# A vision tower in one kernel: two halves of eight tiles beside 35 frame steps become four groups of four on two lanes beside 131

## The chip, the cores and the metric

The kernel runs on 1 core of one Trainium2 chip. The metric is the device time of one execution in microseconds. It stands at 923.76 us before the change, the median of 3 runs (923.54 to 924.99).

## The reference, cut to what matters

32 sequences of 64 frames make 2,048 tokens of 64 channels. Each frame has 75 vertices with 3 values, and three graph layers turn it into one token:

```python
def _layer(x, A, W, b, g, be, m, v, relu):
    x = jnp.einsum('btvc,co->btvo', x, W)       # 3 -> 128 -> 128 -> 64 channels
    x = jnp.einsum('uv,btvo->btuo', A, x)       # 75 x 75, over a frame's vertices
    x = (x + b - m) * (g * jax.lax.rsqrt(v + EPS)) + be
    return jax.nn.relu(x) if relu else x
...
h = x.mean(axis=2)                              # over the 75 vertices
h = h + attn_block(layernorm(h))
h = h + ffn_block(layernorm(h))
```

`attn_block` has a layer norm, a projection in, a causal convolution of 3 taps, SiLU, a running sum over the sequence, a gate, a projection out, a second layer norm and a GELU layer of 256. `ffn_block` has a root-mean-square norm, attention of 4 heads of 16 (2 for keys and values, rotary, causal) over the 64 frames of a sequence, another such norm, a router that takes the best 2 of 8 experts, and the experts' SiLU layers of 170, computed for all tokens and weighed by the router's gates.

## The kernel before, in words

**Frame steps.** 12 frames make a step, 171 steps (`NSTEP`) make all 2,048 frames. Each step goes through four engines. On TensorE: `layer0` (8 bf16 matmuls, L351), `mix` (the 75 x 75 matrix, 8 fp32 matmuls of two instructions each, L365) and `layer1` (6 matmuls of a high and a low part, L374 to L376). ScalarE does half of the first ReLU (L796), copies the mix's high parts (L792) and does the second ReLU (L808). VectorE does the other half of the first ReLU (L1182), the low parts (L1177) and the sum over a frame's vertices (L1195). GpSimd multiplies the 12 x 75 values by the mean of `A` (L1058) before that sum. TensorE works on `layer0` two steps ahead, `mix` one step ahead, and VectorE's low parts are three ahead of its sums. Every eighth step `gx_sums` (L340) makes the next 96 frames' input, which ScalarE and VectorE split into three bf16 parts (L785, L1108 to L1112); SyncE takes them through DRAM. Of the 171 steps 136 (17 x 8) run in a hardware loop and the last 35 (`REST`) are unrolled.

**Beside the steps.** The 2,048 tokens are 16 tiles of 128. The first 8 tiles (half 0) go through the last graph layer (L442), `attn_block` and the making of queries and keys beside the 35 unrolled steps. What goes beside which step is written out by hand in a function `beside(s)` on each engine. In those steps ScalarE does VectorE's half of the first ReLU too (L802). The norms' inverse roots are a reciprocal on VectorE (L1247), a Sqrt on ScalarE (L816) and three instructions on VectorE (L1129 to L1132).

**The tail.** After the last step come the last layer and `attn_block` of half 1, with half 0's attention placed between its pieces by hand (`attend(d, k)`), then half 1's attention. Three runs of 16, 16 and 20 matmuls without a use (`stay_warm`, L582) stand in it. GpSimd clears the values' buffer (L1072, L1075), makes the low parts of the experts' weights (L1081) and adds the residual (L1087).

**Experts.** 88 blocks: 8 chunks of 2 tiles times 11 blocks of 128 hidden units. `up` (L719, L720) makes two products in high and low parts, ScalarE does SiLU (L1023), VectorE multiplies (`hidden`, L1457), `down` (L731) is 3 blocks behind. VectorE weighs a tile by its gates (L1560), reduces it over the 8 experts (L1567) and adds the residual (L1573). The first two chunks are unrolled and carry the router of half 1, four chunks run in a loop, two are unrolled. Four tiles go out in one DMA.

Engines take their instructions in the written order and wait on semaphores, so whatever stands behind a wait on an engine waits too.

## Time and profile before

| | us |
|---|---|
| median of 3 runs | 923.76 |
| the profiled execution | 923.16 |
| its span, first to last instruction | 921.4 |
| TensorE busy, share of the span | 857.9 (93%) |
| VectorE busy | 678.1 (74%) |
| ScalarE busy | 576.8 (63%) |
| GpSimd busy | 349.5 (38%) |
| mean granted TensorE clock, share of 2.4 GHz | 0.966 |

In the profile PE is TensorE, PEld its weight loads, DVE VectorE, ACT ScalarE, POOL GpSimd and SP SyncE. Busy times are of instructions and overlap between engines. Ends of matmuls are modelled, so their durations overlap, and the pitch of starts says more. The rows in a later section say where a stretch, a wait or an instruction of interest lies.

### The profile page before, as it was taken

Reading aid. Unit: us, or ns where it says so; the run is one execution under the profiler, and the core shown is the slowest. Engines: PE = TensorE matmul, PEld = TensorE weight load, DVE = VectorE, ACT = ScalarE, POOL = GpSimd, SP = SyncE. Lnnn points to the kernel's source line nnn. Section 1 sums busy time; section 2 is a strip of 40 time slices with the busy share of each in tenths; the row PEclk is TensorE's granted clock in tenths of the full one; section 3 lists DMA queues with packets and bytes.
Section 4 is the critical chain, followed back from the end, with each engine's and each line's share of the span. In section 5 each row is a group of like instructions: output and inputs, shape, how many; then the busy total and the mean of one; then the engine's idle time right before and its main releaser. Section 6 shows DMA issues by size and latency. Waiting matters only on the chain.

```text
span 921.4 us, 18099 instructions
## 1 busy us (share of the span) xinstructions
PE 857.9 (93%) x6596; PEld 786.7 (85%) x6596; DVE 678.1 (74%) x1112; ACT 576.8 (63%) x940; POOL 349.5 (38%) x184
## 2 busy tenths in 40 slices
PE   4999999999999999999999999999999578689997
PEld 3999999999999999999999998898877355378996
DVE  4777877787778777877777778869485665667776
ACT  2666666666666666666666667777676444644332
POOL 2345544555555555555555554444344300000000
PEclk8999999999999999999999999999999779769999
DMA  4200100000000000000110011000000000000000
GB/s 150 84 6 21 21 15 6 21 21 15 6 21 21 14 6 21 21 14 7 21 21 13 8 21 21 10 14 10 12 12 1 1 1 1 0 2 1 7 6 12
DMA packets 25179, 15.72 MB, mean 17 GB/s; under 512 B 22210, under 2 KB 23860, under 8 KB 24890
## 3 DMA queue, kind: packets, MB, share of 16 engines
q1 hardware_dynamic: 25146, 15.29, 6.7%
q8 instruction: 20, 0.33, 0.1%
q14 instruction: 13, 0.11, 0.0%
HBM read 11.91 MB, written 3.38 MB: 17 GB/s over the span
## 4 chain that ended last, share of the span: by engine, by line
PE 79%; DVE 12%; ACT 4%; issue 3%; DMA 1%; DVEq 0%; POOL 0%; SPq 0%; ACTq 0%
PE ps L365 37%; PE ps L351 8%; PE ps L374 7%; PE ps L375 7%; PE ps L376 7%; PE ps L731 2%; PE ps L719 1%; DVE buf L1457 1%; DVE n_tok L1567 1%; PE ps L582 1%; PE ps L720 1%; DVE buf_r L1177 1%; PE ps L340 1%; DVE buf L1195 1%; PE ps L492 1%
## 5 line engine op out<-in xcount | busy, mean ns | idle before, releaser
L1058 POOL TENSOR_TENSOR buf<-buf,mean_a 128x900 f32<-128x900 f32 x170 | 330.9, 1946 | 376.1 <-ACT buf L808 368.6
L365 PE MATMUL ps<-gcn_sb,buf 113*128 113x150 f32 x2736 | 390.5, 294 | 6.2 <-DVE buf_r L1177 5.3
L365 PEld LDWEIGHTS ps<-gcn_sb,buf 113*128 113x128 f32 x2736 | 360.7, 190 | 8.1 <-DVE buf_r L1177 6.4
L1177 DVE TENSOR_TENSOR buf_r<-ps,buf_r 128x450 fp32r<-128x450 f32 x342 | 212.4, 625 | 87.7 <-ACT buf_r L792 87.5
L808 ACT ACTIVATE buf<-ps,c,bn_t 128x900 f32<-128x900 f32 x171 | 188.4, 1102 | 108.3 <-PE ps L376 107.8
L792 ACT ACTIVATE buf_r<-ps 128x450 fp32r<-128x450 f32 x342 | 187.0, 548 | 93.2 <-PE ps L365 93.0
L1195 DVE TENSOR_REDUCE buf<-buf 128x900 f32 (+1 forms) x171 | 184.7, 1080 | 2.5 <-POOL buf L1058 2.2
L1182 DVE TENSOR_SCALAR buf<-ps 113x512 f32<-113x512 f32 x140 | 96.7, 691 | 73.4 <-PE ps L351 73.4
L374 PE MATMUL ps<-buf_r,w1g_h 128*128 128x450 f32 x342 | 143.5, 419 | 1.3 <-ACT buf L808 1.3
L375 PE MATMUL ps<-buf_r,w1g_h 128*128 128x450 f32 x342 | 125.6, 367 | 0.0
L376 PE MATMUL ps<-buf_r,w1g_l 128*128 128x450 f32 x342 | 124.9, 365 | 0.0
L351 PEld LDWEIGHTS ps<-w_b,buf_g 128*113 128x113 bf16 x1368 | 100.2, 131 | 24.7 <-issue 12.6
L796 ACT ACTIVATE buf<-ps 113x512 f32<-113x512 f32 x171 | 100.7, 589 | 18.2 <-PE ps L351 18.1
L351 PE MATMUL ps<-w_b,buf_g 128*113 128x128 bf16 x1368 | 104.9, 220 | 6.8 <-DMA buf_g<-gx_rows 6.1
L376 PEld LDWEIGHTS ps<-buf_r,w1g_l 128*128 128x128 f32 x342 | 64.5, 189 | 6.1
L374 PEld LDWEIGHTS ps<-buf_r,w1g_h 128*128 128x128 f32 x342 | 64.2, 188 | 4.9 <-issue 1.6
L375 PEld LDWEIGHTS ps<-buf_r,w1g_h 128*128 128x128 f32 x342 | 65.0, 190 | 2.7
L1023 ACT ACTIVATE buf_p<-ps 128x256 f32<-128x256 f32 (+1 forms) x88 | 33.4, 384 | 54.0 <-PE ps L720 43.5
L719 PE MATMUL ps<-buf_r,w_h 128*128 (+3 forms) x176 | 56.3, 338 | 7.7 <-DVE buf L1457 6.3
L731 PE MATMUL ps<-moe_sb,buf 128*128 128x128 f32 (+2 forms) x352 | 52.6, 274 | 0.0
L1457 DVE TENSOR_TENSOR buf<-buf_p,ps 128x256 f32<-128x256 f32 (+1 forms) x88 | 35.5, 417 | 20.6 <-ACT buf_p L1023 17.2
L731 PEld LDWEIGHTS ps<-moe_sb,buf 128*128 128x128 f32 (+1 forms) x352 | 47.7, 195 | 0.0
(188 smaller groups left out, 633.1 us busy)
## 6 DMA issues: line engine op xcount, KB each, us to landing
gx_rows<-gx_parts SPq DMA_DIRECT2D x22, 126.6 KB, 3.7
buf_g<-gx_rows SPq DMA_DIRECT2D x43, 63.3 KB
moe_sb<-moe SPq DMA_DIRECT2D x1, 2064.0 KB, 12.6
x_tile<-x SPq DMA_DIRECT2D x22, 84.4 KB, 3.5
buf_g<-gx_rows SPq DMA_DIRECT2D x43, 42.2 KB
tail_sb<-tail SPq DMA_DIRECT2D x1, 1269.5 KB, 7.9
buf_g<-gx_rows SPq DMA_DIRECT2D x43, 21.1 KB
gcn_sb<-gcn SPq DMA_DIRECT2D x1, 586.0 KB, 3.9
```

The lines of the kernel that those rows point to most:

```text
L351: mm = pe.matmul(ps[0:BR, 2 * b // BLOCKS, b % (BLOCKS // 2) * C1:(b % (BLOCKS // 2) + 1) * C1], gxr[:, half, at:at + BR], w0_b[:], start= ...
L365: mm = pe.matmul(g_ps[:, v, at:at + 2 * V], h1[:, par, b, :], g("mix", BR)[:, b % 2 * 2 * V:(b % 2 + 1) * 2 * V], start=(k == 0), stop=(k ...
L374: pe.matmul(h2_ps[:, v, :], w1g_h[:], gh[:, par, cols], start=True, stop=False)
L375: pe.matmul(h2_ps[:, v, :], w1g_h[:], gl[:, par, cols], start=False, stop=False)
L376: mm = pe.matmul(h2_ps[:, v, :], w1g_l[:], gh[:, par, cols], start=False, stop=True)
L731: mm = pe.matmul(ps[:, 4 + CHUNK * c + t, e * C:(e + ne) * C], hh[0:rows, b, t * P:(t + 1) * P], m("w2", rows)[:, b * 2 * C:(b * 2 + ne) * ...
L792: act.activation(gh[:, par, v * HALF:(v + 1) * HALF], g_ps[:, v, :], ACT.Copy).then_inc(g_high, 1)
L796: act.activation(h1[:, par, 0:BLOCKS // 2, :].rearrange("v k c -> v (k c)"), h1_ps[:, 0, :], ACT.Relu).then_inc(h1_ready[0], 1)
L808: act.activation(split(h2[:, par, :], 2), h2_ps, ACT.Relu, bias=c1[:, 0:1], scale=bn_t[:, 1, C1:C1 + 1]).then_inc(h2_ready, 1)
L1058: pool.tensor_tensor(split(h2w[:, s % 2, :], SF), split(h2[:, s % 2, :], SF), mean_a[:].rearrange("p (a v) -> p a v", a=1).to_broadcast([P ...
L1177: dve.tensor_tensor(gl[:, par, cols], g_ps[:, v, :], gh[:, par, cols].bitcast(F32), ALU.subtract).then_inc(g_ready, 1)
L1195: dve.tensor_reduce(sums[:, col], split(h2w[:, par, :], SF), AX.X, ALU.add).then_inc(h2w_free, 1)
```

## The change

The 16 tiles become 4 groups of 4 tiles (`NG`, `GT`). A group belongs to one of two lanes (`g % 2`), and a lane has its own semaphores, its own buffers and one PSUM bank: 6 or 7, the latter shared with `gx_sums`. Every piece of a group's work, from the last graph layer to the gates, has a place in a table, and each engine asks at each step which group's pieces stand there. The loop has 40 steps, and 131 are unrolled. Group 0 starts at unrolled step 5, group 1 at 49, group 2 at 90 and group 3 four blocks after the experts have begun; a place beyond the last step is an expert block.

```diff
-LOOP = NSTEP // STEPS - 4
+LOOP = 5
...
-WARM = (16, 16, 20)
...
+PLACES = dict(
+    last_layer=0, h_tokens=1, rsqrt_0=1, h_residual=2, normalise_0=3, turn_0=4, scale_0=5, mixer_in=5, x_norm_0=5,
+    copy_xc=6, convolve=6, silu=7, turn_xc=8, skip=8, copy_tok=9, running_sums=9, gate_y=10, mixer_out=11,
+    add_mixer=12, square_1=13, rsqrt_1=13, add_x=14, normalise_1=15, turn_1=16, scale_1=17, fc1_a=17, gelu_a=18,
+    fc1_b=19, gelu_b=20, fc2=21, add_mlp=22, square_2=23, rsqrt_2=23, normalise_2=25, turn_2=26, x_norm_2=26,
+    scale_2=27, qk_0=27, rotate_0=28, qk_1=29, rotate_1=30, fold=31, keys_a=32, keys_b=33, make_values=34,
+    copy_values=35, scores_0=36, mask_0=37, shift_0=38, scores_1=38, exp_0=39, mask_1=39, shift_1=40, probs_0=40,
+    copy_p0=41, exp_1=41, probs_1=42, copy_p1=43, values=44, divide=45, turn_y=46, copy_y=47, project=47,
+    add_attention=48, rsqrt_3=48, residual=49, scale_twice=50, turn_tokens=51, tokens_high=52, tokens_low=53,
+    router=54, logits=55, router_exp=56, softmax=57, first=58, second=59, gates=60)
...
+WHEN = (places_from(5), places_beside_gx(49), places_from(90), places_from(REST + 4))
```

`places_beside_gx` shifts group 1's pieces that write bank 7 past the steps where `gx_sums` uses it. A group's TensorE pieces are two matmuls of 256 columns where there was one of 512 for 8 tiles (scores of two tiles fill the bank at once). TensorE's order in the expert stage, and the weighing of frames on GpSimd:

```diff
+            for j in range(MOE_BLOCKS + LAG):
+                if j < MOE_BLOCKS:
+                    up(j)
+                while done < MOE_BLOCKS and done + down_lag(done) <= j:
+                    down(done)
+                    for grp in range(NG):
+                        pieces(grp, REST + done)
+                    done += 1
...
-                    pool.tensor_tensor(split(h2w[:, s % 2, :], SF), split(h2[:, s % 2, :], SF),
...
+                for n in range(PARTS):
+                    cols = slice(n * SF // PARTS, (n + 1) * SF // PARTS)
+                    a = pool.tensor_tensor(split(h2w[:, par, :], SF)[:, cols, :], split(h2[:, par, :], SF)[:, cols, :],
```

VectorE is 3 blocks ahead there and ScalarE too (`hidden(j)` or `silu(j)`, then the pieces of place `REST + j - LAG`); in the frame steps VectorE does the pieces of `s + 2`. `PARTS` is 3. The inverse roots and the sums over the experts are GpSimd's now:

```diff
+            def rsqrt(g, n, eps, then=None):
...
+                if then is not None:
+                    link(pool.tensor_scalar(row_v[:, 1, rows], row_s[:, rows], (1.0 + then) / C, eps * then,
+                                            ALU.mult, ALU.add))
+                link(pool.tensor_scalar(row_v[:, 0, rows], row_s[:, rows], 1.0 / C, eps, ALU.mult, ALU.add))
...
+                link(pool.tensor_tensor(y, e, exponent[:, 0:norms, rows], ALU.pow))
+                link(pool.tensor_tensor(t, y, y, ALU.mult))
+                link(pool.tensor_tensor(t, t, e, ALU.mult))
+                link(pool.tensor_scalar(t, t, -0.5, 1.5, ALU.mult, ALU.add))
+                pool.tensor_tensor(t, t, y, ALU.mult).then_inc(scaled[g % LANES], 1)
...
+            def expert_sum(c):
...
+                n = NE * C // 2
+                while n >= C:
+                    link(pool.tensor_tensor(eo[:, :, 0:n], eo[:, :, 0:n], eo[:, :, n:2 * n], ALU.add))
+                    n //= 2
+                pool.tensor_tensor(y_tok[:, two, :], eo[:, :, 0:C], h_tok[:, two, :], ALU.add).then_inc(out_ready, 1)
```

`expert_sum` takes the place of VectorE's reduction and of the residual's addition; VectorE keeps the multiplication by the gates, whose tiles go round PSUM banks 6, 4 and 5 (at first 4 and 5), and the first `down` of a chunk is 4 blocks behind instead of 3. All 88 blocks are unrolled, and two tiles go out in one DMA. Further:

- The `stay_warm` matmuls go, but for the 4 at the start.
- In the unrolled steps VectorE does its half of the first ReLU again (`h1_relu`, for `s + 4 < steps`), and ScalarE's `h1_relu_rest` goes. ScalarE's `beside(s)` stands in step `s`, where `beside(s - 1)` did.
- ScalarE first copies the whole of `gx_sums`' result to SBUF (`gx_full`), and the three bf16 parts are made from that. TensorE's next `gx_sums` waits for this copy (`gx_copied`) instead of the third part.
- The high parts of the experts' weights are made in 4 pieces on ScalarE at unrolled steps 0 to 3, the low parts in 8 pieces on GpSimd at steps 4 to 11.
- The values' buffer has its own place and is cleared once at the start, `hh` and `act_h` lie in `buf_g`, scores and the router's arrays in the experts' weights once these are read, tokens in a buffer of their own.

## Rows read from the trace of the kernel before

**Rows 1.** Windows by stage: length, each engine's busy us (instructions), mean TensorE clock, DMA share, GB/s.
```profile
27.24:550.83 523.59, 523.59 (x4185) 502.69 (x4184) 409.05 (x595) 361.65 (x561) 263.93 (x136) 1.00 0.07 16
550.83:712.27 161.44, 151.65 (x1118) 135.12 (x1116) 119.82 (x176) 119.42 (x188) 65.08 (x35) 1.00 0.05 11
717.98:742.50 24.52, 14.26 (x46) 7.47 (x44) 14.94 (x22) 9.99 (x16) 8.45 (x5) 0.66 0.00 1
781.00:821.85 40.85, 28.92 (x210) 18.51 (x206) 26.22 (x67) 21.18 (x39) 3.54 (x2) 0.74 0.00 1
844.41:915.50 71.09, 67.64 (x569) 65.60 (x567) 52.60 (x123) 26.73 (x70) 0.00 (x0) 1.00 0.03 6
```
**Rows 2.** Timeline of one looped step, all engines: start, us, engine, line, what, idle before.
```profile
534.60 1.94 POOL L1058 TENSOR_TENSOR buf<-buf,mean_a 128x900 f32<-128x900 f32 x1 [1.83 <-ACT buf L808]
...
536.55 0.63 DVE L1177 TENSOR_TENSOR buf_r<-ps,buf_r 128x450 fp32r<-128x450 f32 x1 [0.40 <-ACT buf_r L792]
...
537.46 2.27 PE L365 MATMUL ps<-gcn_sb,buf 113*128 113x150 f32 x16
537.66 0.69 DVE L1182 TENSOR_SCALAR buf<-ps 113x512 f32<-113x512 f32 x1 [0.48 <-PE ps L351]
```
**Rows 3.** Chain of work that ended last, in order of time: start, us, what.
```profile
651.57 1.11 PE ps L485 x2
...
656.47 3.81 PE ps L492 x32
...
766.26 0.36 PE ps L623 x8
766.63 0.46 PE ps L602 x4
...
772.58 0.22 PE ps L612 x2
```
**Rows 4.** Timeline of a step of the unrolled part, GpSimd and VectorE.
```profile
576.69 1.94 POOL L1058 TENSOR_TENSOR buf<-buf,mean_a 128x900 f32<-128x900 f32 x1 [1.82 <-ACT buf L808]
576.85 1.81 DVE L1236 TENSOR_SCALAR row_v<-row_s 128x8 f32<-128x8 f32 x1
...
578.58 0.16 DVE L1238 TENSOR_SCALAR row_v<-row_s 128x8 f32<-128x8 f32 x1
```
**Rows 5.** Timeline of GpSimd's first instructions.
```profile
0.27 0.11 POOL L1706 MEMSET const-float32-1.0<- 128x1 f32 x1
0.30 0.11 POOL L1706 MEMSET const-bfloat16-1.0<- 128x1 bf16 x1
```
**Rows 6.** Groups of GpSimd's instructions by form: busy us, mean ns, idle before.
```profile
L1081 POOL TENSOR_TENSOR w_l<-moe_sb,w_h 128x1360 fp32r<-128x1360 f32 x2 | 6.1, 3068 | 0.1
...
L1075 POOL MEMSET buf<- 64x64 f32 x2 | 0.5, 226 | 0.1
```
**Rows 7.** Timeline of the experts, TensorE and VectorE.
```profile
882.76 0.36 PE L719 MATMUL ps<-buf_r,w_h 128*128 x1
...
883.67 0.36 PE L719 MATMUL ps<-buf_r,w_h 128*128 x1
883.69 0.42 DVE L1457 TENSOR_TENSOR buf<-buf_p,ps 128x256 f32<-128x256 f32 x1 [0.49 <-ACT buf_p L1023]
...
887.74 1.06 DVE L1567 TENSOR_REDUCE n_tok<-buf_t 128x64 f32<-128x512 f32 x1
...
890.94 0.39 PE L719 MATMUL ps<-buf_r,w_h 128*128 x1 [0.35 <-DVE buf L1457]
```
**Rows 8.** One line's instructions (ScalarE, L1023): ns min/median/max, first and last start.
```profile
L1023 ACT ACT_TABLE_LOAD  x3: 1283/1283/1283, 816.3 to 838.1; - x3
```
**Rows 9.** Timeline of the end, VectorE.
```profile
915.50 1.29 DVE L1560 TENSOR_TENSOR buf_t<-ps,d_tok 128x512 f32<-128x512 f32 x2 [1.14 <-PE ps L731]
916.71 1.92 DVE L1567 TENSOR_REDUCE n_tok<-buf_t 128x64 f32<-128x512 f32 x2
```

More of the change, by code:

```diff
@@ L69 @@
 MASKED = -1e30
-HT, HP, HC = TILES // 2, PAIRS // 2, PAIRS // 2 * P
 GT = 4
@@ new lines, with places_from, places_beside_gx @@
+WRITES_BANK = ("last_layer", "turn_0", "mixer_in", "turn_xc", "running_sums", "mixer_out", "turn_1", "fc1_a", "fc1_b",
+               "fc2", "turn_2", "qk_0", "qk_1", "fold", "make_values", "scores_0", "scores_1", "probs_0", "probs_1",
+               "values", "turn_y", "project", "turn_tokens", "router")
+def places_from(base):
+    return {name: base + at for name, at in PLACES.items()}
+def places_beside_gx(base):
+    out, late = {}, 0
+    for at in range(max(PLACES.values()) + 1):
+        here = [name for name, a in PLACES.items() if a == at]
+        for name in here:
+            if name not in WRITES_BANK:
+                out[name] = base + at + late
+        for name in here:
+            if name in WRITES_BANK:
+                while (base + at + late) % STEPS in (STEPS - 1, 0):
+                    late += 1
+                out[name] = base + at + late
+    return out
@@ L506, in keys @@
[L506 to L520 removed]
+                for n, name in enumerate(("wq", "wk")):
+                    mm = pe.matmul(ps[:, bank_of(g), n * GC:(n + 1) * GC], w(name, par * C, par * C + C),
+                                   n_ch[rows, g % LANES, :], start=True, stop=True)
@@ L716, in up @@
                         pe.wait_ge(free, k - 1)
-                    o = ps[0:rows, bank + step % 2, 0:CT]
+                    o = ps[0:rows, bank + k % 2, 0:CT]
                     part = slice(b * P, b * P + rows)
-                    pe.matmul(o, hi[:, part], f_r[:, cols], start=True, stop=False)
-                    pe.matmul(o, lo[:, part], f_r[:, cols], start=False, stop=True).then_inc(done, 1)
-            def down(k, step, i):
-                c, b = divmod(step, NHB)
+                    tokens = f_r[:, c * CT:(c + 1) * CT]
@@ L930, in _ @@
+            def beside(s):
+                if s < PIECES:
+                    if s == 0:
+                        act.wait_ge(moe_loaded, 16)
+                    hi, name = ((w1_h, "w1"), (w3_h, "w3"))[s // 2]
+                    half = slice(s % 2 * NHID // 2, (s % 2 + 1) * NHID // 2)
+                    act.activation(hi[:, half], m(name)[:, half], ACT.Copy).then_inc(wh_ready, 1)
+                for grp in range(NG):
+                    pieces(grp, s)
             with act.Fori(0, LOOP) as i:
@@ L1046, in _ @@
+            for j in range(MOE_BLOCKS):
+                silu(j)
+                for grp in range(NG if j >= LAG else 0):
+                    pieces(grp, REST + j - LAG)
         @block.gpsimd
@@ L1062, in _, with beside @@
+            def beside(s):
+                if 4 <= s < 4 + 2 * PIECES:
+                    weights_low(s - 4)
+                for grp in range(NG):
+                    pieces(grp, s)
             pool.wait_ge(mean_ready, 1)
@@ new lines, in beside, with hidden @@
+            def beside(s):
+                if s < 4:
+                    prepare(s)
+                if s + 2 < REST:
+                    for k in range(NG):
+                        pieces(k, s + 2)
+            with dve.Fori(0, LOOP) as i:
+                tile(i, 0)
+            tile(LOOP, REST)
+            def hidden(k):
+                b = k % NHB
+                rows = block_of_hidden(b)[0]
+                dve.wait_ge(silu_ready, k + 1)
+                dve.wait_ge(e3_summed, k + 1)
+                dve.tensor_tensor(hh[0:rows, b, :], act_h[0:rows, k % 2, :], ps[0:rows, 2 + k % 2, 0:CT],
+                                  ALU.mult).then_inc(hh_ready, 1)
@@ L1605, in layout @@
+            for j in range(MOE_BLOCKS + LAG):
+                if j < MOE_BLOCKS:
+                    hidden(j)
+                c, left = divmod(j - LAG, NHB)
+                if left == NHB - 1 and c >= 0:
+                    weigh(c, 0)
+                if left == 0 and 0 < c:
+                    weigh(c - 1, 1)
+                for k in range(NG if j >= LAG else 0):
+                    pieces(k, REST + j - LAG)
+            weigh(CHUNKS - 1, 1)
 def layout(inputs):
```

1556 lines of the change are left out of this document (719 added, 837 removed).

## The prediction

> **What bounds the kernel now.** I read the windows by stage first [rows 1]. In the looped frame steps (136 of 171, from 27.24 to 550.83) TensorE is busy all the time: 523.59 / 136 = 3.85 us a step. VectorE works 409.05 / 136 = 3.01 us of a step, ScalarE 361.65 / 136 = 2.66, GpSimd 263.93 / 136 = 1.94; so 0.84, 1.19 and 1.91 us of theirs are free. The next 34 step distances, up to 712.27, carry the first half's work beside them and take 161.44 us, 30.5 more than 34 x 3.85 = 130.9. Then comes a tail for the second half and attention, from 717.98 to the first expert block at 821.85, 103.9 us: in its first part TensorE is busy 14.26 of 24.52 us at a mean granted clock of 0.66, in its last 28.92 of 40.85 at 0.74, the two levels being 1.2 and 2.4 GHz. From 844.41 the experts run at full clock, TensorE busy 67.64 of 71.09. So TensorE is the bound in the frames and the experts, and between them it is a chain of small dependent steps. That stretch is what can be won; the TensorE work in it only moves.
>
> **The step's own slack** [rows 2]. VectorE's second low part ends at 537.18 (536.55 + 0.63); the mix that overwrites its bank from half-way on starts at 537.46 and takes some 2.1, so that bank is wanted at 538.5. A VectorE piece may come 1.3 us late beyond the 0.48 idle before L1182: 1.78 us in a lone step. GpSimd's weighing ends at 536.54, and VectorE is through its own step's second low part one period later, at 540.98: a GpSimd piece has 4.4 us before VectorE asks for it (normalise stands two places behind its rsqrt, and VectorE does its pieces two steps ahead). ScalarE's 1.19 free us of a step take a 256-column activation, and nearly a table load beside it.
>
> **The change, part by part.** *Frames.* The 171 steps stay. Their 170 distances would take 170 x 3.85 = 654.5, so the last layer 1 would begin at 27.24 + 654.5 = 681.7. On top lies every TensorE piece, since TensorE has no idle time there. The prices are those of the warm chain [rows 3]: 3.81 / 32 = 0.119 for an instruction of 128 columns, 1.11 for 512 columns, 0.46 for a tile's scores, 0.22 for its two transposes, 0.36 for its values (0.40 with colder neighbours). A group of four tiles then costs: last layer 8 x 0.119 = 0.95, three turns 0.66, mixer in 1.1, turn 0.22, sums and out 0.95, fc1 2.2, fc2 16 x 0.119 = 1.9, queries and keys 2.2, fold 1.1, making values 0.55, scores 1.84, probabilities 0.88, values 1.6, turn y 0.22, projection 0.48, tokens 0.44, router 8 x 0.119 = 0.95: 18.2 us. Each of 24 insertions costs a bubble, an estimate of 0.12 (the chain's 1.11 for 512 columns against 8 x 0.119 = 0.95 holds 0.16): 21.1 a group. Groups 0 and 1 lie wholly inside the steps. Of group 2 (base 90) places 0 to 40 lie before step 131: without the second probabilities, values, turn y, projection, tokens and router (4.1) it is 14.1 + 18 x 0.12 = 16.3. Frames: 681.7 + 21.1 + 21.1 + 16.3 = 740.2.
>
> *VectorE and ScalarE beside the steps.* The reciprocal, the three instructions after it and ScalarE's Sqrt with its table load leave them, and tiles go four at a time, so a piece is 0.42 (L1457, 256 columns) where it was 0.69 (L1182, 512). Per group I count 24 us of VectorE over 61 places, 0.4 a step against 0.84 free; the heaviest place (add_mixer: three of 0.42 and one of 0.16) is 1.42, under 1.78. Half of h1's ReLU goes back from ScalarE to VectorE in the unrolled steps, as it is in the loop. Where two groups overlap (some 17 and 20 steps) sums pass 1.78 now and then: I take 4 us for all stalls, 744.2, and with 1.2 for the last layer 1 745.4.
>
> *GpSimd's weighing in three.* In the unrolled part a VectorE instruction on 8 columns took 1.81 us and ended with the weighing that had started 0.16 before it; the next of its kind took 0.16 [rows 4]. VectorE waits for a running weighing. With pieces of 0.65 that wait is at most a third, if VectorE gets in between two. Against it, GpSimd's first memsets start 0.03 apart though each takes 0.11 [rows 5], so pieces with no wait between them may hold on (rival B). The Trainium skill (SBUF — State Buffer, "Who interferes with whom") has the shared ports locked for one whole instruction by whichever engine starts first; by that rule the pieces release them and the sum keeps its 4 us, while rows 5 leave room for B's 24.
>
> *Inverse roots on GpSimd.* Seven tiny dependent instructions (six where one norm is wanted), one of them a power. No row has a tiny two-input one or a power. From below 7 x 0.11 = 0.8 [rows 5]; from above, the dearest GpSimd instruction, 3.07 for 1360 columns [rows 6], for the power and 0.226 for the six others, 4.4. By size the 64-column memset of 0.226 is nearest: seven of it and the waits between, R = 2.2 us, under the 4.4 of a frame step, so nothing there. In the expert stage normalise comes two blocks later, 1.83 us: five chains (group 3's four, group 2's last) at 0.6 each, 3 us. The Trainium skill (GPSIMD Engine Reference, "Instruction dispatch") has a first call of a freshly loaded GpSimd routine pay about 6 us with nothing visible; by it R is 8.2 once or twice, an estimate, and the sum some 4 to 8 us more, and no row here shows such a first call.
>
> *Experts.* An undisturbed block is 883.67 - 882.76 = 0.915 [rows 7], 88 of them 80.5. The reduction of 1.06 on VectorE, two of which a chunk end with TensorE standing still 0.35 and more, becomes GpSimd adds; what it cost is left out of the 80.5. Beside the blocks lie group 3 (18.2) and group 2's rest (4.1) with 29 bubbles (3.5): 25.8. ScalarE now leaves Silu seven times (an exp and the router's exp of group 2; two gelus, two exps and the router's exp of group 3). Each time costs two loads of 1.283 [rows 8], against about half a us idle in a block and as much lateness before TensorE stops: some 1.6, so 11. VectorE has 0.49 idle [rows 7] and as much lateness; add_mixer, the second squares, the masks and the gates pass it, 5 us. Entering (the last ReLU, a table load, blocks three deep) costs 2, and pieces that meet their data a little late 3 in all. Stage: 80.5 + 25.8 + 11 + 5 + 3 + 2 + 3 = 130.3, to 875.7. The 52 warming matmuls go with the tail that they stood in.
>
> *End.* Before, gating takes 1.29 and the reductions 1.92 [rows 9]. Now GpSimd adds 512, 256, 128 and 128 columns, 2.3 at 3.07 / 1360 a column, with 0.3 of waits; the rest stays: 6.2 where it was 5.9. The span is 881.9. The profiled execution took 923.16 for a span of 921.4, so 1.8 lie around it: **884 us**. That execution is 0.6 under the median of the runs, 923.76, which is within what I can price.
>
> **Rivals.** *A, better:* tables and bursts hide behind group 3's matmuls, which give the others time. Without 4 + 11 + 5 + 3 the sum is 861. For: in the loop VectorE and ScalarE have 0.84 and 1.19 to spare. Against: the 34 distances grew 30.5 for 21.5 of matmuls.
> *B, the ports are not released between pieces:* those 30.5 - 21.5 = 9.0 us are stall for two groups in half of the places, so 9 for a whole group, 24 for 2.67 groups instead of 4: 904.
> *C, the expert stage is a chain:* each place waits for in-order engines, the stalls are twice my 24, and TensorE falls to 1.2 GHz at times, as between 781.00 and 821.85 [rows 1]: 908 to 915.
> *D, slower than before:* GpSimd's power is dear. Eleven chains in frames each stall R - 4.4, five beside the experts R - 1.8. With R = 8 that is 39.6 + 31.0 - 3 = 67.6: 952 us. It passes the time before where 16R = 48.4 + 9 + 3 + 39.5, R = 6.2. For: no row prices a power. Against: it works on 4 or 8 columns, and the 1360-column instruction takes only 3.07.
> *E, the placing doesn't fit:* TensorE waits at some place in every group for GpSimd or for bank 7; some 10 us, inside B and C.
>
> **Chances.** Forecast (870 to 898) 0.48, A 0.12, B 0.12, C 0.15, D 0.13, of which 0.12 passes the time before. The range takes in A from 858 on, B and C, and ends at 925 where D begins to count: 0.05 below, 0.12 above. A measurement of this kernel can tell about 0.2% from no change. Faster 0.86, same 0.02, slower 0.12.
>
> **What would show it.** Right: L374's starts 3.8 apart where no TensorE piece lies; frames that end near 745; a granted clock of 1.0 up to the end of the experts; no stretch like the one from 717.98 to 821.85; VectorE's tiny instructions at most 0.8 long in the frames; a GpSimd chain under 4.4; blocks of 0.92 after block 65 and of about 1.7 before. Wrong: a power of several us with VectorE waiting for it (D), tiny VectorE instructions of 1.8 (B), half clock between 746 and 860 (C).

## The result, and the profile after

The changed kernel takes 910.79 us (median of 4 runs, 910.44 to 913.58) against 923.84 for the kernel before (923.54 to 924.99): a ratio of 0.9867, interval 0.985 to 0.9884. It is 13 us faster, a third of the 40 that were forecast, though 910.79 itself lies within the bounds that the prediction gave. The profiled execution took 910.44 for a span of 908.33.

The windows of the profile after, by stage: length, then each engine's busy us (instructions) for TensorE's products, its weight loads, VectorE, ScalarE and GpSimd, mean TensorE clock, DMA share, GB/s. They answer to [rows 1]; the second half's tail, the stretch from 717.98 to 821.85, is gone.

```profile
29.60:183.32 153.72, 153.72 (x1234) 147.85 (x1232) 119.76 (x175) 107.81 (x170) 88.15 (x119) 1.00 0.07 16
183.32:752.46 569.14, 551.41 (x4371) 516.80 (x4370) 462.22 (x750) 399.14 (x631) 329.83 (x472) 1.00 0.06 14
754.48:901.44 146.96, 120.35 (x914) 110.35 (x912) 77.89 (x205) 65.65 (x134) 35.01 (x63) 0.91 0.02 4
901.44:908.33 6.89, 0.27 (x3) 0.13 (x2) 1.29 (x2) 0.00 (x0) 2.90 (x4) 0.68 0.04 10
```

40 looped steps take 153.72 / 40 = 3.84 us each, as before. The last layer 1 starts at 752.46 (forecast: 745.4 with its own 1.2 us, so 744.2), the experts run from 754.48 to 901.44, and the end takes 6.89. Against the sum of the prediction that is 2.4 us late at the start, 5.9 more in the frames, 17.5 more from the last layer 1 to the last product of the experts (147.8 for 130.3, its 1.2 us counted alike), and 0.7 at the end: 26.5 us, the whole difference between the spans, 881.9 and 908.3. In the expert stage TensorE is idle 26.6 of 147 us (146.96 less 120.35 busy) and the mean clock is 0.91.

**The expert stage.** I took the distance between the first products of neighbouring blocks, subtracted 0.915 us and the pieces that TensorE does in it (at the pitch of warm ones, 21.3 us in all), and looked at what is left of each, its rest. The rests add up to 45.1 us. Part of that is waiting and part the clock: TensorE is busy for 22.3 us of the stage at half clock, so by an estimate half of that, 11 us, is slower work, and some 34 us are waits. Largest is block 23, 6.10 us long; VectorE in it (start, us, line, what; the block's first product is at 794.13):

```profile
794.40 0.19 DVE L1465 SCALAR_TENSOR_TENSOR moe_sb<-moe_sb 128x32 f32<-128x32 f32 x1
794.63 0.42 DVE L1296 TENSOR_TENSOR y_tok<-d_tok 128x256 f32<-128x256 f32 x1
795.09 0.42 DVE L1297 TENSOR_REDUCE row_s<-y_tok 128x4 f32<-128x256 f32 x1
795.42 0.41 DVE L1582 TENSOR_TENSOR buf_g<-buf_g,ps 80x256 f32<-80x256 f32 x1
795.75 0.17 DVE L1456 TENSOR_REDUCE r_b<-moe_sb 128x4 f32<-128x32 f32 x1
...
797.32 0.42 DVE L1582 TENSOR_TENSOR buf_g<-buf_g,ps 128x256 f32<-128x256 f32 x1
797.66 0.15 DVE L1473 TENSOR_TENSOR r_c<-r_a,r_b 128x4 f32<-128x4 f32 x1
...
799.34 0.43 DVE L1300 TENSOR_TENSOR n_tok<-d_tok,row_t 128x256 f32<-128x256 f32 x1
799.68 0.41 DVE L1582 TENSOR_TENSOR buf_g<-buf_g,ps 128x256 f32<-128x256 f32 x1
```

L1582 is hidden's product, for which TensorE waits; L1465 is the end of the router's first and L1456 to L1481 are its second and its gates, of group 2; L1296, L1297 and L1300 group 3's squares and normalising. hidden comes at 795.42, 797.32 and 799.68, where a block of 0.92 us wants one each. The next large one is block 33, the inverse root of group 3's third norm (GpSimd, then VectorE, then TensorE):

```profile
817.25 0.20 POOL L1096 TENSOR_SCALAR row_v<-row_s 128x4 f32<-128x4 f32 x1 [7.97 <-DVE row_s L1297]
817.53 0.20 POOL L1098 TENSOR_SCALAR row_v<-row_s 128x4 f32<-128x4 f32 x1
817.81 1.65 POOL L1101 TENSOR_TENSOR row_t<-row_v,exponent 128x8 f32<-128x8 f32 x1
819.53 0.20 POOL L1102 TENSOR_TENSOR row_t<-row_t 128x8 f32<-128x8 f32 x1
...
820.39 0.20 POOL L1105 TENSOR_TENSOR row_t<-row_t 128x8 f32<-128x8 f32 x1
```
```profile
820.63 0.42 DVE L1300 TENSOR_TENSOR n_tok<-d_tok,row_t 128x256 f32<-128x256 f32 x1 [2.81 <-POOL row_t L1105]
```
```profile
821.20 0.42 PE L523 MATMUL ps<-gcn_sb,n_tok 128*128 128x128 f32 x2 [2.76 <-DVE n_tok L1300]
```

The chain is 820.59 - 817.25 = 3.34 us, of which the power is 1.65 on 8 columns (1.01 on 4) and the tiny ones stand 0.28 apart. Around these two stalls TensorE runs at half clock (0.50, 1.2 GHz): for 10.2 us from 794.7, which is behind block 22's wait of 1.41 us and 0.6 us into block 23, and for 6.8 us from 822.0, behind block 33's wait of 2.76. A third time, 6.8 us from 880.0, begins in block 70, beside the router's small instructions of group 3. One window of the second, and ten blocks late in the stage at full clock:

```profile
822.00:828.80 6.80, 6.80 (x28) 5.74 (x26) 2.82 (x6) 1.79 (x5) 0.00 (x0) 0.50 0.00 0
887.30:896.51 9.21, 9.21 (x84) 9.21 (x82) 5.20 (x12) 3.84 (x10) 1.56 (x2) 1.00 0.01 2
```

A block without a piece takes 9.21 / 10 = 0.92 at full clock, as in [rows 7]; block 35, which has none either, takes 1.73 at half.

**The frames.** Of the 170 distances I made the same sum. The rests come to 22.1 us, most of it in steps in which VectorE is over 90 per cent busy, among them 51 and 52, and 153 to 155, where group 1's router meets group 2's normalising. From step 155 (686.00 to 692.76, 6.76 us long), VectorE and GpSimd, which answer to [rows 4]:

```profile
685.56 0.70 DVE L1474 TENSOR_SCALAR r_c<-r_c 128x4 f32<-128x4 f32 x1
686.30 0.18 DVE L1475 RECIPROCAL r_d<-r_c 128x4 f32<-128x4 f32 x1
686.52 0.47 DVE L1476 TENSOR_TENSOR r_a<-r_a,r_d 128x4 f32<-128x4 f32 x1
687.03 0.69 DVE L1477 TENSOR_TENSOR r_b<-r_b,r_d 128x4 f32<-128x4 f32 x1
687.75 0.19 DVE L1479 TENSOR_TENSOR moe_sb<-moe_sb,r_a 128x32 f32<-128x32 f32 x1
```
```profile
685.48 2.23 POOL L1062 TENSOR_TENSOR buf<-buf,mean_a 128x300 f32<-128x300 f32 x3
```

Beside the weighing of three pieces three small instructions take 0.70, 0.47 and 0.69, none as long as the 1.81 of [rows 4], and L1475 between them takes 0.18: VectorE gets in between two pieces.

**The start.** The first layer 1 is at 29.60 and not at 27.24. GpSimd's first instructions, and VectorE's first:

```profile
6.96 0.13 POOL L1050 MEMSET exponent<- 128x32 f32 x1
7.02 1.00 POOL L1052 MEMSET vb<- 128x1088 f32 x1
8.08 0.36 POOL L1055 MEMSET vb<- 64x32 f32 x2
```
```profile
4.56 3.54 DVE L1184 TENSOR_SCALAR bn_e<-gcn_sb 128x128 f32<-128x128 f32 x1 [4.56 <-DMA gcn_sb<-gcn]
```

VectorE's first instruction took 2.35 us in the profile before; here it ends at 8.10, just behind the zeros of vb (7.02 + 1.00 = 8.02).

### The profile page after: what moved, and what is told of

Its sections match the earlier page's. It is cut to its first block, busy times and chain, and to the rows that moved or that the text cites. A ratio compares the mean times of both kernels' runs of the same rounds, so it can differ in the third digit from the quotient of the medians.

```text
span 908.3 us, 17403 instructions
## 1 busy us (share of the span) xinstructions
PE 843.7 (93%) x6592; PEld 789.1 (87%) x6592; DVE 676.4 (74%) x1165; ACT 580.3 (64%) x947; POOL 465.7 (51%) x669
## 4 chain that ended last, share of the span: by engine, by line
PE 74%; DVE 16%; ACT 4%; issue 2%; POOL 2%; DMA 1%; SPq 0%; DVEq 0%; POOLq 0%; ACTq 0%
PE ps L462 35%; PE ps L448 7%; PE ps L471 6%; PE ps L473 6%; PE ps L472 6%; DVE buf_r L1244 3%; PE ps L817 2%; DVE buf L1262 2%; PE ps L801 2%; DVE buf L1249 2%; PE ps L802 1%; PE ps L602 1%; PE ps L437 1%; DVE buf_g L1582 1%; PE ps L633 1%
## 5 line engine op out<-in xcount | busy, mean ns | idle before, releaser
L1062 POOL TENSOR_TENSOR buf<-buf,mean_a 128x300 f32<-128x300 f32 x510 | 384.6, 783 | 318.7 <-ACT buf L863 308.7
L1244 DVE TENSOR_TENSOR buf_r<-ps,buf_r 128x450 fp32r<-128x450 f32 x342 | 209.6, 623 | 52.0 <-ACT buf_r L853 50.6
L1262 DVE TENSOR_REDUCE buf<-buf 128x12 f32<-128x900 f32 (+1 forms) x171 | 184.7, 1080 | 3.6 <-POOL buf L1062 3.5
L1249 DVE TENSOR_SCALAR buf<-ps 113x512 f32<-113x512 f32 x171 | 117.8, 689 | 91.8 <-PE ps L448 90.5
L448 PE MATMUL ps<-w_b,buf_g 128*113 128x128 bf16 x1368 | 107.2, 221 | 9.6 <-DMA buf_g<-gx_rows 7.4
L1038 ACT ACTIVATE buf_g<-ps 128x256 f32<-128x256 f32 (+1 forms) x88 | 33.1, 384 | 76.1 <-PE ps L802 65.0
L1582 DVE TENSOR_TENSOR buf_g<-buf_g,ps 128x256 f32<-128x256 f32 (+1 forms) x88 | 36.3, 418 | 58.4 <-ACT buf_g L1038 45.1
L801 PE MATMUL ps<-f_r,w_h 128*128 128x256 f32 (+1 forms) x176 | 58.8, 352 | 8.5 <-DVE buf_g L1582 6.0
L817 PE MATMUL ps<-moe_sb,buf_g 128*128 128x128 f32 (+2 forms) x352 | 54.6, 284 | 1.8 <-DVE buf L1592 1.8
L1146 POOL TENSOR_TENSOR buf<-buf 128x512 f32<-128x512 f32 (+2 forms) x24 | 20.1, 837 | 67.9 <-DVE buf L1592 66.6
```

The lines of the kernel that those rows point to most:

```text
L448: mm = pe.matmul(ps[0:BR, 2 * b // BLOCKS, b % (BLOCKS // 2) * C1:(b % (BLOCKS // 2) + 1) * C1], gxr[:, half, at:at + BR], w0_b[:], start= ...
L1062: a = pool.tensor_tensor(split(h2w[:, par, :], SF)[:, cols, :], split(h2[:, par, :], SF)[:, cols, :], mean_a[:].rearrange("p (a v) -> p a ...
L1244: dve.tensor_tensor(gl[:, par, cols], g_ps[:, v, :], gh[:, par, cols].bitcast(F32), ALU.subtract).then_inc(g_ready, 1)
L1249: dve.tensor_scalar(h1[:, par, BLOCKS // 2:, :].rearrange("v k c -> v (k c)"), h1_ps[:, 1, :], 0.0, None, ALU.max).then_inc(h1_ready[1], 1)
L1262: dve.tensor_reduce(sums[:, col], split(h2w[:, par, :], SF), AX.X, ALU.add).then_inc(h2w_free, 1)
```

## The experiments

Each was timed in five rounds beside the kernel before; us are medians, the ratio is to that kernel with its interval. Where one is compared with the changed kernel, take e13 with it: that kernel again.

**e13, the changed kernel once more.** 

> The changed kernel unaltered, once more. Theory: its runs lie between 909 and 915 us, a wider spread than that of the kernel before (923 to 925), because in step 155 and in the expert stage TensorE's clock falls in one run and not in the next; the median is 911 to 913.5, and e1 (912.5) and e9 (911.8) are no slower than it. Rival: it repeats 910.8 within 0.3 us, and e1 really is 1 to 2 us slower.

911.66 us (910.58 to 912.81), ratio 0.9876 (0.9861 to 0.9891). The same kernel's two medians differ by 0.9 us, and single runs by 3. Its profile has step 155 at 7.56 us, with half clock from 691.3, where the first had 6.76 at full clock, and 148.7 us for the expert stage, where that had 147.0. So a difference of 1 to 2 us from the changed kernel can't be told from none, and a stage of one profile compared with that of another carries up to 1.7 us of the same kind.

### Which of the costs is it

**e3, no tables.** Gelu, Exp of groups 2 and 3 beside the experts left out:
```diff
-                    act.activation(ff[:, g % LANES, fb, :], ps[:, bank_of(g), n * GC:(n + 1) * GC], ACT.Gelu,
+                    act.activation(ff[:, g % LANES, fb, :], ps[:, bank_of(g), n * GC:(n + 1) * GC], ACT.Silu if g == 3 else ACT.Gelu,
...
-                act.activation(s, s, ACT.Exp, scale=HD ** -0.5).then_inc(exp_ready[g % LANES], 1)
+                act.activation(s, s, ACT.Copy if 2 * g + par >= 5 else ACT.Exp, scale=HD ** -0.5).then_inc(exp_ready[g % LANES], 1)
...
-                act.activation(ep[:, lane_tiles(g), :], lg[:, lane_tiles(g), :], ACT.Exp).then_inc(lexp_ready[g % LANES], 1)
+                act.activation(ep[:, lane_tiles(g), :], lg[:, lane_tiles(g), :], ACT.Copy if g >= 2 else ACT.Exp).then_inc(lexp_ready[g % LANES], 1)
```


> In the expert stage no ScalarE function leaves Silu's table: group 3's Gelu becomes Silu, and the exponents of group 3, the second one of group 2 and the router's of groups 2 and 3 become plain copies (so those functions are left out of the computation). The instructions stay, at about their durations; 14 table loads of 1.28 us go. Theory: each of the seven excursions costs TensorE 1.1 to 1.9 us: the expert stage falls from 147 to about 136 and the time to about 900 us (898 to 903). Rival: the table loads stand beside work that is late anyway (VectorE's bursts, the inverse roots), and only 2 to 4 us come back: 907 to 909. Second rival, the clock: where the table loads also let TensorE's clock fall, more than 14 us come back, under 897.

904.26, ratio 0.9797 (0.9782 to 0.9811): 7 us less. The expert stage takes 138.9 us, 8.0 less:

```profile
755.94:894.89 138.95, 119.23 (x914) 110.31 (x912) 78.16 (x205) 47.83 (x120) 35.11 (x64) 0.89 0.02 4
```

Six of the seven blocks with loads give 0.6 to 1.5 each, the seventh (18) nothing; blocks 37 to 39 grew by 3.7 in all, since the half clock now lay on them (17.1 us from 817.0). That is between the theory's 11 and the rival's 2 to 4.

**e4, no power.** The root is left out everywhere (the step behind it has constants that keep the values small):
```diff
-link(pool.tensor_tensor(y, e, exponent[:, 0:norms, rows], ALU.pow))
+link(pool.tensor_tensor(y, exponent[:, 0:norms, rows], exponent[:, 0:norms, rows], ALU.mult))
...
-link(pool.tensor_scalar(t, t, -0.5, 1.5, ALU.mult, ALU.add))
+link(pool.tensor_scalar(t, t, -1e-6, 0.5, ALU.mult, ALU.add))
```


> GpSimd's power instruction (1.02 us for 4 columns, 1.64 for 8) is replaced by a multiplication of two constants (about 0.2 us), and the step after it has constants that keep the values small, so the inverse root is left out of the computation; the count of instructions stays. Theory: the chain from the squares to the root falls from 2.5 and 3.3 us to 1.7 and 1.9; in the frames that stands inside the slack and gives 0 to 1 us; in the expert stage it takes the wait out of the blocks with rsqrt_2 and rsqrt_3 of group 3 (2.8 and 1.3 us of waiting there) and part of the clock's fall behind them: 3 to 6 us in all, 905 to 908. Rival: the router's bursts on VectorE make those blocks late, not the chain: under 1.5 us, 909.5 to 911. Second rival: the frames' places wait for the chain too: 900 or less.

898.89, ratio 0.9737 (0.9724 to 0.975): 12 to 13 us less, twice the theory. The expert stage falls by 8.3 to 138.7: blocks 11, 33 and 59 by 0.7, 1.5 and 0.8, and behind them blocks 34 to 37 and 71 to 73 by 2.6 and 1.9, because there the clock now holds. So of the 8.3 about 3 are the shorter chains themselves and 4.5 the clock behind the waits. The window of that stage, this kernel's:

```profile
749.42:888.09 138.67, 113.95 (x915) 104.47 (x913) 77.47 (x205) 65.88 (x134) 29.83 (x64) 0.96 0.02 4
```

The mean clock is 0.96 for 0.91, with one period at half in place of three after 760. The frames give 3.1 (steps 51, 52 and 115 among them), so the second rival is right in part: chains in the frames were waited for too. Another 1.6 is the start, by luck: here VectorE's first instruction ends at 7.06, as the zeros of vb begin (7.04), and not at 8.10 behind them; nothing in the edit touches it.

**e6, no search.**
```diff
-if at["first"] == s:
+if at["first"] == s and g < 2:
...
-if at["second"] == s:
+if at["second"] == s and g < 2:
```


> The search for the largest and second largest router value (11 small VectorE instructions each group) is left out for groups 2 and 3, so their gates are computed from what lies there. Theory: the bursts cost blocks 22, 23, 68, 69 and 70 what they are over (1.7, 4.95, 0.8, 0.2 and 2.9 us), and the clock falls at 794.7 and 880.0: 5 to 8 us less, 903 to 906. Rival (it is GpSimd's share: sum of experts and power beside these): under 2 us, 909 to 911.

908.96, ratio 0.9841 (0.9828 to 0.9853), 2 to 3 less. The stage falls by 5.2 to 141.7, the theory's lower end: block 23 by 2.1, 70 by 1.6, and 68, 69, 71 and 72 by 2.9 together, and blocks 35 to 37 by 1.6, while the first seven blocks took 1.3 back (0.8 in e13 too, where nothing was changed) and blocks 49, 50, 60 and 61 took 2.0.

**e15, the three together,** in the expert stage only. 

> In the expert stage alone, together: no table but Silu's (as e3), no power (as e4, for the inverse roots of group 3 and the last of group 2), no first and second (as e6). Theory: they are different waits and nearly add up: the stage's 147 us fall by 18 to 22 to 125 to 129, the time to 889 to 893. Rival: they are in part the same waits, and the half clock is counted more than once: 10 to 15 us less, 896 to 901.

888.02, ratio 0.9622 (0.9609 to 0.9636): 23 us less. The stage takes 126.0 us:

```profile
755.40:881.30 125.90, 109.92 (x913) 103.21 (x912) 73.76 (x183) 48.03 (x120) 30.18 (x64) 0.97 0.02 5
```

147.0 - 126.0 = 21.0, and 8.0 + 8.3 + 5.2 = 21.5: the three nearly add up. Both baselines are one profile of the changed kernel; from e13's 148.7 the three are 9.8, 10.0 and 7.0, 26.8 in all, and together 22.8, so up to 4 us may be shared between them. One wait counted thrice they are not. 24.1 of the 45.1 us are left, spread thinly (blocks 23, 15, 4 and 59 have 1.8 to 2.3 each).

**e16, no sum of experts** (`n = C // 2`, so that the three halvings are left out). 

> GpSimd's three summing steps of each pair of tiles are left out (1.28, 0.60 and 0.46 us alone, up to twice 1.19 for the first beside VectorE), only the last addition stays. Theory: with the ports free, VectorE's gate weighing and the small instructions of the router beside it do not wait (block 37, 49, 59, 70): 2 to 4 us less than the changed kernel: 907 to 910. Rival: the sum stands beside TensorE's work and costs nothing: within 1 us of it. Second rival: the inverse roots and the next weighing wait for GpSimd's queue, 5 us or more.

911.53, ratio 0.9872 (0.9855 to 0.9889). The stage takes 147.1 us, as it was; only the end is 2.7 us shorter. The rival holds: beside the experts the sum costs nothing here.

**e12, a burst by itself.** Twelve linked instructions of 4 tiles' tmp8 behind block 80.
```diff
+if j - LAG == 80:
+    for _ in range(12):
+        link(dve.tensor_tensor(own(tmp8, 3), own(tmp8, 3), own(all_expert, 3), ALU.mult))
```


> The changed kernel with 12 more small VectorE instructions in a chain (the size of the router's first and second together) behind block 80, where VectorE has nothing but hidden. It measures a burst by itself. Theory: 12 times some 0.25 us from start to start plus hidden's 0.42 is 3.4 us for a block of 0.92, of which about one block is covered by the buffers: TensorE waits 1.5 to 2.2 us, the clock holds, 912.5 to 913 in all. Rival (the wait also lets the clock fall): the blocks behind it take 1.7 us for 0.92 over 3.4 to 10.2 us and the price is 4 to 8 us: 914.5 to 919. Second rival: the buffers cover it: 911.

VectorE and TensorE at the burst (start, us, line, what, in brackets the idle time before and who ended it):

```profile
899.50 3.11 DVE L1609 TENSOR_TENSOR moe_sb<-moe_sb,tail_sb 128x32 f32<-128x32 f32 x12
902.65 0.75 DVE L1582 TENSOR_TENSOR buf_g<-buf_g,ps 128x256 f32<-128x256 f32 x2
```
```profile
903.13 0.39 PE L801 MATMUL ps<-f_r,w_h 128*128 128x256 f32 x1 [1.65 <-DVE buf_g L1582]
```

3.11 us of burst make TensorE wait 1.65, its block takes 2.84 for 0.92, and the clock holds in this profile: 1.9 us, as the theory said. The median, 916.86 (915.06 to 921.31), is 5 above e13, though, and that lies in the rival's 914.5 to 919, not in the theory's 912.5 to 913. The profiled execution took 915.39, one of the two shortest, 2.6 above e13's profiled 912.81; beside the changed kernel's first profile it has 1.7 more in step 155, 0.6 in step 59 and 1.2 in the first blocks, all ahead of the burst. Whether the clock fell behind the burst in the longer executions no trace shows, so the rival is refuted for one execution only.

### Are the places at fault

**e7, group 1's router spread.**
```diff
+WHEN[1].update(first=117, second=119, gates=121)
```


> Group 1's places first, second and gates go from 112, 113 and 114 to 117, 119 and 121, away from add_mlp, square_2 and normalise_2 of group 2 (112, 113, 115). Theory: VectorE is over 90 per cent busy in frame steps 153, 154 and 155 and they take 1.5, 1.6 and 3.0 us more than they should; spread, 3 to 5 us of these 6.1 come back: 906 to 908. Rival: the small instructions wait for the ports beside GpSimd's pieces wherever they stand, and the sum stays: 910 to 911.

906.9, ratio 0.982 (0.9807 to 0.9833). Steps 153 to 155 of this kernel:

```profile
674.74:686.10 11.36, 11.36 (x92) 10.89 (x92) 10.30 (x19) 7.87 (x12) 8.83 (x16) 1.00 0.12 19
```

11.36 / 3 = 3.79 us each, where they were 5.30, 5.37 and 6.76: all 6.1 us went. The small instructions are as many as before. 4 to 5 us of it reach the median; this profile's expert stage takes 148.7, as e13's.

**e1, zeros of vb later** (the three memsets move into unrolled steps 0 to 2). 

> Only the zeros and ones of vb move, from GpSimd's prologue into its unrolled frame steps 0 to 2 (1.00 and twice 0.36 us there, in steps in which GpSimd is busy some 2.3 of 3.79 us). Theory: in the changed kernel they hold up VectorE's first instruction (3.54 us long where it was 2.35), everything behind it comes 1 us later and TensorE then works longer at its lower clock, so that the first layer-1 matmul stands at 29.60 instead of 27.24. Then this one starts it at 27.2 to 27.6 and takes 2.0 to 2.4 us less than the changed kernel: about 908.5 us. Rival: the late start comes from elsewhere (more semaphores, a longer program to load): then 910.8, and the first layer-1 matmul stays at 29.6. Second rival: the zeros cost in the unrolled steps what they save: 910 to 911 with the start at 27.3.

912.5, ratio 0.989 (0.9875 to 0.9906), no gain. The first layer 1 comes at 27.70, 1.9 earlier as the theory said, but the frames took 1.6 more (step 155: 8.07 us with 2.7 at half clock) and the experts 1.2 more.

**e10, both.** 

> The zeros of vb later (as in e1) together with group 1's router spread (as in e7). Theory: e1's profile started 1.9 us earlier and lost it again in step 155 (8.07 us at half clock for 6.76) and in the expert stage; with the spread step 155 is clean, so here the start's 1.0 to 1.9 us stand beside e7's gain: 904.5 to 906 against e7's 906.9. Rival: a start that is earlier is given back wherever it is, through the place at which TensorE's clock falls: 906.5 to 908.

905.89, ratio 0.9803 (0.979 to 0.9815): 1.0 less than e7, at the edge of what can be told.

**e9, low parts of w1 and w3 later** (steps 19 to 26 for 4 to 11). 

> Only weights_low moves, from the unrolled steps 4 to 11 to 19 to 26, away from group 0's first inverse root (place 6). Theory: with three weighing pieces (2.3 us), a piece of weights_low (0.91) and the power (1.64) GpSimd has more work in frame steps 46 to 50 than a step of 3.79 us holds, goes late until step 52 and doubles the length of VectorE's convolution beside it (0.80 to 0.88 us for 0.40 to 0.48): steps 51 and 52 return from 4.49 and 5.20 to 3.8 and 3.9, which is 2.0 us less: 908 to 909. Rival: ScalarE and VectorE make these steps long (silu and convolution), and nothing changes: 910 to 911.

911.75 (908.08 to 918.9), ratio 0.9874 (0.9843 to 0.9904). Steps 51 and 52 fell from 4.49 and 5.20 to 3.78 and 3.89, the 2.0 us of the theory. The changed kernel had the convolution beside a GpSimd that had gone late, the first fence; in e9 it is as in the second:

```profile
232.77 0.80 DVE L1336 TENSOR_SCALAR buf_ch<-xc_pad,tail_sb 128x256 f32<-128x256 f32 x1
233.60 0.87 DVE L1337 SCALAR_TENSOR_TENSOR buf_ch<-xc_pad,tail_sb,buf_ch 128x256 f32<-128x256 f32 x1
```
```profile
231.28 0.40 DVE L1336 TENSOR_SCALAR buf_ch<-xc_pad,tail_sb 128x256 f32<-128x256 f32 x1
231.72 0.48 DVE L1337 SCALAR_TENSOR_TENSOR buf_ch<-xc_pad,tail_sb,buf_ch 128x256 f32<-128x256 f32 x1
```

The total moved little; in this profile (915.12) step 155 took 8.69 us at half clock and the expert stage 2.8 more than in the changed kernel's.

**e14, the three frame mends together.** 

> The three mends outside the expert stage together: zeros of vb later, low parts of w1 and w3 later, group 1's router spread. Theory: start 1.2 to 1.9, steps 51 and 52 2.0, steps 153 to 155 6.1 and the half clock of step 155 where it falls: 8 to 10 us less than e13: 902 to 905. Rival: the expert stage gives 2 us or more of it back, as in e7's profile (148.7 us there for 147.0): 905 to 907.

900.07 (898.43 to 904.92), ratio 0.9768 (0.9748 to 0.9787): 11.6 less than e13 on the same chip, more than the sum of the single medians, and more than theory and rival said. Its profile has 9.7 less than e13's in the frames and 1.6 at the start, which are the three mends with the half clock of step 155. It also has 145.1 us in the expert stage for e13's 148.7, where nothing was changed, so some 2 to 4 us of the gain are not the frames'; why they came is open.

**e2, weighing in one** (`PARTS = 1`). 

> The weighing on GpSimd is one instruction again (PARTS = 1), all else as in the changed kernel. Theory: VectorE's small instructions are let in between two of the three pieces (the longest ones are 0.5 to 0.96 us in the changed kernel's frames, a piece is 0.78), so with one instruction of some 2.05 us they wait up to 2 us again, steps with chains of small instructions grow, and the frames take 5 to 25 us longer: 916 to 935 us. In exchange GpSimd is busy 0.3 us less per step, which is worth nothing, as it is not the bound. Rival (the ports are not released between pieces, rival B of the prediction): the three pieces buy nothing, the time stays at 909 to 912 or falls by 1 to 3 us. The expert stage has no weighing and stays at 147 us in either case.

918.04, ratio 0.9936 (0.9922 to 0.9949): 6 to 7 more. Its profile, the longest of the five at 920.72, has 7.5 more in the frames and 2.3 more in the expert stage, where nothing was changed. L1474 in it and in the changed kernel (ns min/median/max):

```profile
L1474 DVE TENSOR_SCALAR r_c<-r_c x4: 169/170/1882, 469.6 to 890.2; 128x4 f32<-128x4 f32 x4
...
L1474 DVE TENSOR_SCALAR r_c<-r_c x4: 170/435/704, 466.9 to 878.5; 128x4 f32<-128x4 f32 x4
```

The longest is 1.88 us, for 0.70. The prediction's rival B falls: the pieces let VectorE in. They have a price: steps 51 and 52 take 3.78 and 3.89 here, for 4.49 and 5.20, as a weighing in one is 0.3 us shorter and GpSimd doesn't go late.

**e5, group 3 four blocks later** (`places_from(REST + 8)`). 

> Group 3's places all lie four blocks later (base REST + 8), nothing else changes. Theory: in the changed kernel the router's small VectorE instructions of group 2 (places 148 to 150) fall on the same blocks as add_mixer, square_1, add_x and normalise_1 of group 3 (147 to 150): block 23 takes 6.10 us where its neighbours need 0.92, and TensorE works at half clock for 10.2 us from 794.7. Apart, block 23's excess of 4.95 us and most of that period go: 4 to 7 us less, 904 to 907. Rival: each burst is late by itself (the router alone fills two blocks on VectorE), and only 1 to 3 us come back: 908 to 910. Second rival: the stall only moves to the next meeting: 910 to 912.

924.41, ratio 1.0015 (1.0003 to 1.0027): 13 slower, all of it in the stage (160.9 us), against all three readings. Block 23 did fall from 6.10 to 0.92. But group 3's norms now meet the ends of chunks. At the third norm, GpSimd, VectorE and TensorE of this kernel:

```profile
832.51 0.20 POOL L1103 TENSOR_TENSOR row_t<-row_t,row_v 128x8 f32<-128x8 f32 x1
832.80 0.20 POOL L1104 TENSOR_SCALAR row_t<-row_t 128x8 f32<-128x8 f32 x1
833.09 0.20 POOL L1105 TENSOR_TENSOR row_t<-row_t 128x8 f32<-128x8 f32 x1
833.25 2.73 POOL L1146 TENSOR_TENSOR buf<-buf 128x512 f32<-128x512 f32 x3
```
```profile
833.32 1.47 DVE L1300 TENSOR_TENSOR n_tok<-d_tok,row_t 128x256 f32<-128x256 f32 x1 [1.60 <-POOL row_t L1105]
```
```profile
834.93 0.66 PE L523 MATMUL ps<-gcn_sb,n_tok 128*128 128x128 f32 x2 [3.15 <-DVE n_tok L1300]
```
```profile
829.47:844.84 15.37, 11.84 (x49) 9.40 (x47) 6.46 (x12) 1.98 (x6) 5.83 (x11) 0.65 0.02 5
```

GpSimd's sum starts 0.07 us before VectorE's normalising, which takes 1.47 for 0.42 beside it; four blocks take 15.4 us at a mean clock of 0.65, and half clock comes twice for 13.7 us. The first norm fares alike (the sum from 783.26, the normalising from 783.33, again 1.47; blocks 15 and 16 take 5.50 and 4.91 us, for 3.61 and 2.26). These two meetings have the largest rests of the stage, some 9 and 7 us; the others I didn't take apart. A place that is free for VectorE was not free for GpSimd.

### A version that beats both

**e8, new places.** The mends of e14, and group 3 from REST + 1 with one more block ahead of each normalising, group 2's router where group 3 has nothing.
```diff
+for _late, _from in enumerate(("normalise_0", "normalise_1", "normalise_2", "scale_twice")):
+    for _name, _at in PLACES.items():
+        if _at >= PLACES[_from]:
+            WHEN[3][_name] += 1
...
+WHEN[2].update(softmax=148, first=151, second=153, gates=155)
+WHEN[3].update(second=WHEN[3]["first"] + 2, gates=WHEN[3]["first"] + 4)
```


> Places alone, the computation is whole: zeros of vb in the unrolled steps; the low parts of w1 and w3 from steps 4 to 11 to steps 19 to 26, away from rsqrt_0; group 1's router at 117, 119, 121; group 3 from REST + 1 with one more block between each inverse root and what needs it; group 2's and 3's first, second and gates two blocks apart. Theory: the sum of the single gains (start 1.9, steps 51, 52 and 153 to 155 some 5, block 23 and its clock 5, the waits for inverse roots in the expert stage 3 to 5): 12 to 17 us less than the changed kernel: 894 to 899. Rival: the gains overlap or return as other meetings and as periods at half clock: 903 to 909.

892.84, ratio 0.9654 (0.9639 to 0.9668). Frames 714.7, stage 139.4 us.

**e11, new places again.** Group 2's first, second and gates at REST + 36, 38, 40, group 3's at REST + 67, 69, 71, both exponents at REST + 45 and what follows two later. 

> As e8, and in the expert stage further: group 2's first, second and gates to blocks 36, 38 and 40, where VectorE has nothing else; group 3's to 67, 69 and 71, behind the sum of experts; both exponents of group 3 in one place, so that two of ScalarE's table loads go and everything behind them stands two blocks later. Theory: in e8's profile blocks 27 and 73 are 3.3 and 2.5 us over, and the second excursion of the exponents costs 1.7: 5 to 7 us less than e8: 886 to 888. Rival (e5's lesson: a place that is free for VectorE meets GpSimd's queue instead): 892 to 897. Second rival: group 3's tokens, now two blocks before they are needed, hold up block 66: 889 to 892.

887.93 us (885.73 to 889.66), ratio 0.9616 (0.9602 to 0.963), with the computation whole. With both exponents in one place ScalarE loads tables twice less. Its expert stage:

```profile
744.86:877.05 132.19, 113.89 (x915) 104.94 (x913) 78.49 (x205) 63.39 (x132) 36.12 (x64) 0.96 0.02 5
```

132.2 us for 147.0, with as many VectorE instructions (205). It is 23 us below the changed kernel and 36 below the one before. By places alone, the change comes to within 4 us of the forecast, which was made for other places and is not borne out by that.

## Why the prediction missed

- **What bounds, and what goes: right.** The tail is gone, TensorE's work moved, the frames' step kept its 3.84, and the kernel is faster.
- **The start, taken as unchanged: wrong by 2.4.** I read GpSimd's first memsets [rows 5] and not that new ones follow them, though VectorE's first instruction already waited for them before. e1: without the zeros of vb there it is 1.9 earlier. With the same prologue the first layer 1 comes at 28.95 to 29.65 in the profiles, so 0.7 us of it varies.
- **TensorE's pieces in the frames, 58.5: too dear.** At the pitch of warm ones they come to 47.0 and, with the few us of the rests that no busy VectorE explains, to some 52.
- **VectorE's stalls in the frames, 4: far too low.** 17 of the 22.1 us of rests stand where VectorE is over 90 per cent busy. I compared one group's heaviest place, 1.42, with the slack of a lone step, 1.78, and waved the overlap of two groups through. e7 shows 6.1 us in three steps of it. By luck the too dear pieces hid more than half of this: the frames are off by 5.9 where the stalls are off by some 18.
- **GpSimd's chain, R = 2.2: it is 3.34 with two norms,** within the bounds (0.8 to 4.4), and in a frame step the slack of 4.4 covers it, but not next to the low parts of w1 and w3: weighing 2.24, low part 0.91 and the chain 3.36 are 6.5 us in a step of 3.84, GpSimd goes late, and some four steps on the convolution paid (e9; e4 and e2 show the same 2.0 us). In the experts I priced five chains at 3 us in all, and the power alone was worth 8.3 (e4): 3 as length of the chains, 4.5 as clock. The Trainium skill (GPSIMD Engine Reference, "Instruction dispatch") has a first call cost about 6 us: no such gap shows in the trace. The first power starts at 215.78, 0.28 us behind the instruction before it, and took 1.66 like the others on 8 columns.
- **The pieces of the weighing: right in what they let in.** Small instructions wait up to 0.70 and not 1.9 (e2). The rule of the Trainium skill (SBUF — State Buffer, "Who interferes with whom"), a lock of the shared ports for one whole instruction, fits the 0.70 beside pieces of 0.77.
- **The experts, 130.3: the failed step,** two thirds of the miss. The term that was mis-sized is the 24 us of stalls (11 + 5 + 3 + 2 + 3), at full clock throughout; the same sum of the trace is 45.1 us, some 34 of waits and 11 of half clock. Its table loads, 11, were about right (8.0 by e3). VectorE's bursts, 5, missed that two groups' places coincide and that a chain of 12 tiny instructions is 3.1 us, over three blocks: the search alone is 5.2. The five chains, 3, were worth 8.3 by the power alone. The pieces were 21.3 for 25.8. I named such a stage as rival C (twice 24, the clock falling), with its time, 908 to 915, which is where the kernel came out. That C's time fits so well is in part luck: the start and the frames add 8 us that C did not have, and the cheaper pieces take 4.5 off. It had a chance of 0.15 because I trusted that what passes a block's slack costs only what it passes it by. In e12's profile this holds for a lone burst (3.1 us cost 1.9) at full clock; its median lies some 3 us above that. Elsewhere the clock makes waits dearer, as a block takes 1.73 for 0.92 as long as it stays low: the half clock from 822.0 follows a wait of 2.76 us and goes in e4, where that block is 1.5 us shorter, and in e15 a single period of half clock is left of the stage's four. Whether it takes a long wait or several close together, no run tells apart.
- **The end: right** (6.9 for 6.2). A and D fell, B too (e2); of E's 10 us nothing was told apart from VectorE's stalls.

Open is what the 24.1 us that remain in e15 are made of one by one, why e12's median lies higher than its profile explains, and why step 155 falls to half clock in one execution and not in another.

## What to carry to other kernels

Where work of several groups is placed into steps by a table, add up each engine's time step by step over all groups, GpSimd's queue and what it locks included, before pricing stalls: one group against one slack is no test of it. A place is free only if it is free on every engine that shares the stretch (e5), and moving three router pieces by five to seven steps was worth a third of the change. Where TensorE has little to spare and its clock has room to fall, price a stall with the half clock that may follow it, and repeat the kernel unaltered before believing a gain of 1 or 2 us.

## Unexpected of the hardware

- GpSimd's power takes 1.65 us for 8 columns and 1.01 for 4, beside 0.20 for an addition or multiplication of the same size.
- VectorE's first instruction in the prologue, begun at 4.56, ends at 8.10, behind a GpSimd memset that began only at 7.02. Where that memset is moved away (e1) it ends at 7.17, and in one profile with it (e4) at 7.06.
- A VectorE instruction that starts 0.07 us behind a GpSimd one takes 1.47 us for 0.42 (twice in e5), one beside the weighing pieces 0.80 for 0.40.
- The clock falls in step 155 in one execution and not in another: 6.76 and 6.77 us (the changed kernel, e16) against 7.56 to 8.69 in eight other profiles with the same work there, one of them the same kernel (e13).
